# Expert rows that carry their target row and gate, expert outputs scattered inside the expert stage, gate and up products made turned from staged weights, and the output projection moved in TensorE's order

## What was changed

Each expert row becomes 258 values wide: 256 of the row, then the row number it goes back to, then its gate. Rows that only fill a tile carry a row number outside the result. In the expert stage ScalarE multiplies the output with the gate while it copies it out of PSUM, and GpSimd scatters it into the DRAM tensor `routed`, which lies in the order of the tokens; the shared stage reads `routed` with plain loads and VectorE adds it. VectorE copies the gate and up weights of each tile's expert into a staging buffer (the expert number is read into one of its registers), and these are now the stationary operand, so the hidden values come out turned and their own turn goes. The plan of where each output lies goes. The second scatter round of a batch waits for the first, as both use the same two extra columns. In the attention stage the projection of tile t-3 moves from ahead of the weighing loop to behind its first half.

```diff
+        expert_in = nc.dram_tensor("expert_in", [E * EROWS + P, DX], F32, kind="Internal").ap()
+
+        routed = nc.dram_tensor("routed", [2 * B * T, D], F32, kind="Internal").ap()
 
...
-                    sp.wait_ge(s_eturn, p * RING + (r + 1 - RING))
+                    sp.wait_ge(s_target, p * (2 * RING) + 2 * (r + 1 - RING))
...
+            pool.wait_ge(s_const, 11)
+            nc.gpsimd.iota(zero_rows[:, D:D + 1], pattern=[[0, 1]], base=2 * B * T, channel_multiplier=0,
+                           allow_small_or_imprecise_dtypes=True).then_inc(s_const, 1)
+            pool.wait_ge(s_const, 12)
+            nc.gpsimd.dma_start(expert_in[E * EROWS:E * EROWS + P, :], zero_rows[:]).then_inc(s_spare, 16)
...
-                nc.gpsimd.tensor_copy(slot_i[:, q, :, :], slot[:, bass.ds(b * TPB, TPB), :]).then_inc(s_slot_i, 1)
-
-            def scatter(q, ns):
+                nc.gpsimd.tensor_copy(slot_i[:, q, :, :], slot[:]).then_inc(s_slot_i, 1)
+
+            def scatter(b, q, k):
+
+                if k == 0:
+                    pool.wait_ge(s_gates, b + 1)
+                else:
+                    pool.wait_ge(s_scat[q], (b - q) * (TPB * 16) + 16 + TPB * 16)
+                if since(b, 1):
+                    pool.wait_ge(s_next, b)
                 pool.sem_inc(s_held["pool"], 1)
-                for n in ns:
-                    for k in range(2):
-                        nc.gpsimd.indirect_dma_start(
-                            out=expert_in[:, :], out_offset=bass.IndirectOffsetOnAxis(ap=slot_i[:, q, n, k:k + 1], axis=0),
-                            in_=xn2[:, q, n, :], in_offset=None).then_inc(s_scat[q], 16)
+                nc.gpsimd.tensor_copy(xn2[:, q, :, D], row_id[:, k, :]).then_inc(s_meta, 1)
+                nc.gpsimd.tensor_copy(xn2[:, q, :, D + 1], gates[:, :, k]).then_inc(s_meta, 1)
+                pool.wait_ge(s_meta, b * 4 + 2 * k + 2)
+                pool.wait_ge(s_slot_i, b + 1)
+                pool.sem_inc(s_held["pool"], 1)
+                for n in range(TPB):
+                    nc.gpsimd.indirect_dma_start(
+                        out=expert_in[:, :], out_offset=bass.IndirectOffsetOnAxis(ap=slot_i[:, q, n, k:k + 1], axis=0),
+                        in_=xn2[:, q, n, :], in_offset=None).then_inc(s_scat[q], 16)
+                if k == 1:
+                    nc.gpsimd.tensor_tensor(row_id[:], row_id[:], batch_rows[:], ALU.add).then_inc(s_next, 1)
 
...
-                    pool.wait_ge(s_slot_i, B)
-                    scatter(par, range(TPB))
+                    for k in range(2):
+                        scatter(b - 2, par, k)
...
 
+
+            with pool.Fori(0, MT // RING) as p:
+                for r in range(RING):
+
+                    pool.wait_ge(s_y, p * RING + (r + 1))
+                    pool.sem_inc(s_held["pool"], 1)
+                    nc.gpsimd.indirect_dma_start(
+                        out=routed[:, :], out_offset=bass.IndirectOffsetOnAxis(ap=to_row[:, r:r + 1], axis=0),
+                        in_=yout[:, r % (RING // 2), :], in_offset=None,
+                        bounds_check=2 * B * T - 1, oob_is_err=False).then_inc(s_ystore[r], 16)
+
+            def load_routed(b, h):
+                for k in range(2):
+                    src = routed[bass.ds(b * T + k * B * T, T), :]
+                    nc.gpsimd.dma_start(gath[:, h, k, :, :], src.rearrange("(n p) d -> p n d", p=P)).then_inc(s_gath[h], 16)
 
             for r in range(RING):
                 pool.wait_ge(s_ystore[r], MT // RING * 16)
-            with pool.Fori(0, NT // (2 * TPB)) as p:
+            for h in range(2):
+                load_routed(h, h)
+            with pool.Fori(1, NP) as p:
                 for h in range(2):
 
-                    pool.wait_ge(s_gidx, p * 2 + h + 1)
-                    pool.sem_inc(s_held["pool"], 1)
-                    for r in range(TPB):
-                        for k in range(2):
-                            nc.gpsimd.indirect_dma_start(
-                                out=gath[:, h * TPB + r, k, :], out_offset=None, in_=expert_out[:, :],
-                                in_offset=bass.IndirectOffsetOnAxis(ap=gidx[:, h, r, k:k + 1], axis=0)).then_inc(s_gath[h * TPB + r], 16)
+                    pool.wait_ge(s_final, p * 4 + (2 * h - 2))
+                    load_routed(p * 2 + h, h)
 
...
+                    nc.scalar.activation(etanh[:, q, :], guP[q][:, 0:P], ACT.Tanh, scale=0.5).then_inc(s_eact, 1)
                 if live(i, 0, MT):
 
                     act.wait_ge(s_eturn, i + 1)
                     nc.scalar.activation(xinT[:, r % 2], turnP[r % 2][:, 0:D].rearrange("p (c n) -> p c n", c=DC),
                                          ACT.Copy).then_inc(s_eturnc, 1)
-                if live(i, 5, MT):
-                    q = (r - 5) % RING
-                    act.wait_ge(s_y, i - 4)
-                    act.dma_start(expert_out[bass.ds(i * P - 5 * P, P), :], yout[:, q % (RING // 2), :]).then_inc(s_ystore[q], 16)
                 if live(i, 4, MT):
                     q = (r - 4) % RING
                     act.wait_ge(s_ydone, i - 3)
 
                         h = (q + RING // 2) % RING
                         act.wait_ge(s_ystore[h], (i - 4 - RING // 2 - h) * 2 + 16)
-                    nc.scalar.activation(yout[:, q % (RING // 2), :], yP[q % 2][:, 0:D], ACT.Copy).then_inc(s_y, 1)
+                    act.wait_ge(s_target, i * 2 - 6)
+                    nc.scalar.activation(yout[:, q % (RING // 2), :], yP[q % 2][:, 0:D], ACT.Copy,
+                                         scale=to_gate[:, q:q + 1]).then_inc(s_y, 1)
 
             ewalk(act, estep)
...
 
-            then(nc.vector.tensor_tensor(excl, upto, tiles, ALU.subtract))
-            then(nc.vector.scalar_tensor_tensor(out=shift, in0=excl, scalar=float(P), in1=ebase[:], op0=ALU.mult, op1=ALU.subtract))
-
-            then(nc.vector.tensor_copy(shift_step[:, 0:1], shift[:, 0:1]))
-            then(nc.vector.tensor_tensor(shift_step[:, 1:E], shift[:, 1:E], shift[:, 0:E - 1], ALU.subtract))
-            then(nc.vector.tensor_tensor(shifted, slot[:].rearrange("p t k -> p (t k)")[:, :, None].to_broadcast([P, 2 * NT, E]),
-                                         ebase[:, None, :].to_broadcast([P, 2 * NT, E]), ALU.is_ge))
-            then(nc.vector.tensor_tensor(shifted, shifted, shift_step[:, None, :].to_broadcast([P, 2 * NT, E]), ALU.mult))
-            then(nc.vector.tensor_reduce(yrow, shifted, AX_X, ALU.add))
-            then(nc.vector.tensor_tensor(yrow_i.rearrange("p t k -> p (t k)"), yrow,
-                                         slot[:].rearrange("p t k -> p (t k)"), ALU.add))
...
             def estep(i, r):
+                if live(i, 1, MT):
+
+                    q = (r - 1) % 2
+                    if since(i, 3):
+
+                        dve.wait_ge(s_gu, i - 2)
+                    dve.sem_inc(s_held["dve"], 1)
+                    e = dve.value_load(tile_expert[0:1, bass.ds(i - 1, 1)], min_val=0, max_val=E - 1)
+                    for k in range(DC):
+                        nc.vector.tensor_copy(staged[:, q, k, :], Wgu_sb[k][:, bass.ds(e, 1), :]).then_inc(s_staged, 1)
                 if live(i, 2, MT):
                     q = r % 2
-                    g, u = guP[q][:, 0:F], guP[q][:, F:2 * F]
+                    g, u = guP[q][:, 0:P], guP[q][:, P:2 * P]
                     dve.wait_ge(s_eact, i - 1)
                     if since(i, 4):
 
-                        dve.wait_ge(s_ehT, i - 3)
+                        dve.wait_ge(s_ydone, i - 3)
                     nc.vector.scalar_tensor_tensor(out=ehid[:, q, :], in0=etanh[:, q, :], scalar=1.0, in1=g,
                                                    op0=ALU.add, op1=ALU.mult).then_inc(s_eh, 1)
                     dve.wait_ge(s_eh, i * 2 - 3)
                     nc.vector.scalar_tensor_tensor(out=ehid[:, q, :], in0=ehid[:, q, :], scalar=0.5, in1=u,
                                                    op0=ALU.mult, op1=ALU.mult).then_inc(s_eh, 1)
-                if live(i, 3, MT):
-                    q = (r - 3) % 2
-                    dve.wait_ge(s_ehT, i - 2)
-                    if since(i, 5):
-
-                        dve.wait_ge(s_ydone, i - 4)
-                    nc.vector.tensor_copy(ehidT[:, q, :], ehTP[q][:, 0:P]).then_inc(s_ehTc, 1)
-
+                if live(i, 0, MT):
+
+                    q = r % RING
+                    dve.wait_ge(s_eturn, i + 1)
+                    if since(i, RING):
+
+                        dve.wait_ge(s_ystore[q], (i - RING - q) * 2 + 16)
+                    dve.sem_inc(s_held["dve"], 1)
+                    nc.vector.tensor_copy(to_row[:, q:q + 1], xin[:, q, D:D + 1]).then_inc(s_target, 1)
+                    nc.vector.tensor_copy(to_gate[:, q:q + 1], xin[:, q, D + 1:D + 2]).then_inc(s_target, 1)
+
+            dve.wait_ge(s_rowc, B * 2)
+            dve.wait_ge(s_late, LATE_LOADS * 16)
...
-
```

(130 more changed lines are left out.)

45 lines of the change are left out of this document (20 added, 25 removed).

## What the kernel has to compute

```python
def attention(query, mem):                      # query = layernorm(x)
    q, k, v = query @ Wq.T + bq, mem @ Wk.T + bk, mem @ Wv.T + bv
    scores = einsum('btd,bsd->bts', q, k) / sqrt(256)
    scores = where(scores among the 32 largest of the row, scores, -inf)
    return (softmax(scores) @ v) @ Wo.T + bo
def ffn(x):                                     # x = layernorm(x), 8192 x 256
    shared = silu(x @ Sg) * (x @ Su) @ Sd
    probs = softmax(x @ Wr)
    topk_p, topk_i = top_k(probs, 2)
    routed = sum over a token's two experts e of
             (silu(x @ Wg[e]) * (x @ Wu[e]) @ Wd[e]) * topk_p
    return routed + shared
x = x + attention(layernorm(x), ctx)
out = x + ffn(layernorm(x))
```

## The kernel as it stood

| | before |
|---|---|
| time, median of 3 (lowest to highest) | 1613.61 us (1613.57 to 1615.37) |
| profiled execution: its own time / its span | 1610.84 us / 1609.1 us |
| TensorE matmul busy (PE) | 1496.9 us, 93% |
| VectorE busy (DVE) | 1299.2 us, 81% |
| ScalarE busy (ACT) | 842.4 us, 52% |
| GpSimd busy (POOL) | 716.5 us, 45% |
| attention, 200 to 1000 us: PE / DVE busy | 785.48 / 774.59 of 800 us, granted clock 1.00 |
| experts, 1270 to 1310 us: PE / DVE / ACT busy | 37.72 / 17.14 / 20.81 of 40 us, granted clock 1.00 |
| experts, 1270 to 1310 us: POOL busy | 0.00 of 40 us |
| shared stage, 1470 to 1510 us: PE / DVE / POOL busy | 40.00 / 32.03 / 28.61 of 40 us |
| DRAM traffic | 78.42 MB read, 46.14 MB written |

### Profiler output for the unedited kernel

How to read it: one execution, slowest core, us unless ns; L and a number is a source line. 1 busy time by engine, 2 the same in 40 slices (tenths; PEclk the granted TensorE clock), 3 DMA queues, 4 the chain that set the end, 5 groups by cost and what they waited for, 6 DMA issues and landing times.

```text
span 1609.1 us, 30329 instructions
## 1 busy us (share of the span) xinstructions
PE 1496.9 (93%) x8549; PEld 1161.0 (72%) x8550; DVE 1299.2 (81%) x2247; ACT 842.4 (52%) x1609; POOL 716.5 (45%) x930
## 2 busy tenths in 40 slices
PE   6799999999999999999999999986499999989997
PEld 4477877878777787777877778776377777756664
DVE  0999999999999999999999999993444444458877
ACT  3456666665656666666656666653155555521111
POOL 3234354655546555565555655545400000047775
PEclk9899999999999999999999999997699999999999
DMA  5001102012020120211202112024554444334444
GB/s 167 1 1 54 55 14 68 28 55 82 14 68 28 54 81 14 68 38 44 81 14 68 54 31 64 19 61 128 160 159 144 145 145 150 124 91 134 145 134 147
DMA packets 111584, 126.02 MB, mean 78 GB/s; under 512 B 10296, under 2 KB 103279, under 8 KB 111471
## 3 DMA queue, kind: packets, MB, share of 16 engines
q1 hardware_dynamic: 77230, 71.08, 14.5%
q0 software_dynamic: 12352, 33.59, 6.8%
q10 hardware_dynamic: 21888, 19.93, 3.7%
HBM read 78.42 MB, written 46.14 MB: 77 GB/s over the span
## 4 chain that ended last, share of the span: by engine, by line
PE 50%; issue 27%; DVE 18%; POOL 2%; ACT 2%; DVEq 1%; DMA 1%; SPq 0%; ACTq 0%; POOLq 0%
PE scoreP L1192 22%; PE pvP L1282 7%; PE outP L1192 5%; DVE work L1004 5%; PE pvP L1192 4%; PE turnP L1192 4%; DVE work L1015 3%; DVE best L1010 3%; DVE work L967 3%; PE turnP L1235 2%; PE turnP L1410 2%; PE turnP L1276 1%; POOL expert_in L560 1%; PE scoreP L1423 1%; PE turnP L1439 1%
## 5 line engine op out<-in xcount | busy, mean ns | idle before, releaser
L1282 PE MATMUL pvP<-probT,mem 128*128 128x128 f32 (+1 forms) x3328 | 427.0, 276 | 0.0
L1282 PEld LDWEIGHTS pvP<-probT,mem 128*128 128x128 f32 (+1 forms) x3328 | 404.9, 193 | 3.8 <-ACT probT L757 0.2
L1192 PE MATMUL scoreP<-memT,qT 128*128 128x512 f32 (+1 forms) x1024 | 356.0, 500 | 1.7 <-ACT work L734 1.7
L1010 DVE MAX8 best<-work 128x8 f32<-128x1601 f32 x192 | 349.8, 1822 | 9.4 <-DVE work L1004 3.0
L569 POOL TENSOR_TENSOR work<-work 128x1024 f32<-128x1024 f32 (+1 forms) x128 | 220.5, 1744 | 218.0 <-ACT work L768 216.4
L1192 PEld LDWEIGHTS scoreP<-memT,qT 128*128 128x128 f32 x1024 | 188.5, 189 | 146.7 <-issue 123.1
L643 POOL DMA_INDIRECT work<-expert_out,gidx x128 | 126.4, 987 | 327.9 <-issue 308.5
L1015 DVE MATCH_REPLACE8 work<-best,work 128x1601 f32<-128x1601 f32 x128 | 231.8, 1811 | 0.4 <-issue 0.4
L757 ACT ACTIVATE probT<-turnP 128x512 f32<-128x512 f32 (+1 forms) x256 | 124.8, 515 | 142.9 <-PE turnP L1276 142.8
L1091 DVE SCALAR_TENSOR_TENSOR xnT<-xnT,scoreP 128x128 f32<-128x128 f32 x144 | 41.4, 288 | 141.9 <-ACT xnT L824 141.9
L993 DVE MAX8 best<-work 128x8 f32<-128x1601 f32 x64 | 115.9, 1811 | 47.8 <-ACT work L734 47.6
(11 more groups left out here) (169 smaller groups left out, 2282.6 us busy)
## 6 DMA issues: line engine op xcount, KB each, us to landing
mem<-in_ctx_dram SPq DMA_DIRECT2D x16, 1536.0 KB
mem<-expert_in SPq DMA_DIRECT2D x144, 128.0 KB, 2.0
expert_out<-work ACTq DMA_DIRECT2D x144, 128.0 KB, 1.7
res<-in_x_dram SPq DMA_DIRECT2D x16, 512.0 KB, 7.1
out_dram<-res SPq DMA_DIRECT2D x15, 512.0 KB, 3.2
expert_in<-xn,slot_i POOLq DMA_INDIRECT x128, 2.4
memT<-in_L_ffn_Wd_dram SPq DMA_DIRECT2D x2, 1024.0 KB, 8.2
work<-expert_out,gidx POOLq DMA_INDIRECT x128, 2.8
```

What stands on the lines that cost most here:

```text
L1010: nc.vector.max(b8, rest[:, q, :]).then_inc(s_topk, 1)
L1192: mm = pe.matmul(to, lhsT, rhs, start=(n == 0), stop=(n == len(terms) - 1))
L1282: mm = pe.matmul(pvP[:, h * P:(h + 1) * P], mem[0:rows(c), mq, c, h * P:(h + 1) * P], probT[0:rows(c), c, :], start=(c == 0), stop=(c == S ...
```

## Expected

The prediction took TensorE and VectorE, both nearly full, to bound attention, GpSimd's scatters the passage to the experts, TensorE with VectorE about equal the experts, and TensorE the shared stage. +18 +4 -5 -1 gave 1630 us, range 1604 to 1650.

## Timing with the edit

The kernel now needs 5.4% more time.

The changed kernel takes 1702.56 us (1699.7 to 1703.37, median of 4) beside 1614.05 us for the kernel before: the ratio is 1.0544, with a 95% interval of 1.0526 to 1.0562. It is 88.5 us slower; 1630 us was forecast. The span of the profiled execution grew from 1609.1 to 1701.0 us.

A forecast was written before the change was run, and what follows sets the result against it.

The forecast's parts named there:

- Attention, +18 us for moving the projection: Attention stage: the move removes 0.9 us of waits a batch but adds 2.2 us of TensorE idle, about +18 us.
- Between attention and experts, +4 us: GpSimd's last eight scatters split into two rounds: +6 us, less some 2 us as long VectorE steps go.
- Experts, -5 us: Expert stage: TensorE's tile falls from 1.66 to 1.59 us, -10 us; VectorE's estimated 1.5 to 1.8 us leaves -5 us.
- GpSimd's scatters of the expert outputs, about 1.3 us each, not in the way: Expert stage: each scatter takes GpSimd about 1.3 us, beside VectorE's estimated 1.5 to 1.8 us a tile.
- The end, -1 us for a shorter add-up: Shared stage: it stays TensorE's, and a shorter add-up at the end gives -1 us.
- The faster case, about 1602 us: Attention keeps VectorE's pace, so TensorE's new gap costs nothing, and the expert tile falls to 1.59 us; chance of faster 0.23.

## Afterwards

### Why the prediction was wrong

The forecast was 1630 us with a range of 1604 to 1650; the kernel took 1702.56 us. The direction was right and the size was not: +16 us was forecast, +88.5 us came. The failed step is VectorE's time for a tile of the expert stage: 1.5 to 1.8 us were estimated, without a sum behind it, and it was 2.15 us in the loop.

**The main cause** is VectorE's register load of the expert number in every expert tile. The change makes VectorE copy the tile's gate and up weights, and for that it reads the expert number into a register. With that load left out, and every copy, narrow pass and scatter kept, the kernel took 1618.36 us in place of 1702.56 us. With the load go its register arithmetic and the index steps of the copies, so the 84.2 us are the price of them together. The load holds VectorE's in-order queue for 0.71 us or more (0.30 us for the load, 0.19 us for register arithmetic, the rest small steps and gaps; 0.94 us where the load took 0.53), right behind the last copy of one tile and ahead of the first of the next. A tile of the loop then takes 1.95 us of VectorE's queue at the least and 2.15 us on average. At each of the four turns of the loop VectorE pauses about 3 us more, which it doesn't without the load; why is open. The whole stage lasts 313.0 us for 144 tiles in place of 255.9 us before the change and 233.5 us without the load. Before the change VectorE was busy less than half of the stage (17.14 of 40 us), so it had seemed to have room.

Step by step:

- **Attention, +18 us for moving the projection: right, a little low.** The forecast was that the projection had filled the time in which ScalarE copies the first turned group, and that VectorE has too little slack to make up for it. With the projection moved back, the changed kernel took 1683.86 us (1677.4 to 1686.69), 18.7 us less. The new idle time of TensorE is 0.54 us a tile, as forecast (0.55 us), and the removed one 0.9 us a batch. The working gives 19.5 us (15 batches of 1.3 us each), not 18; from the first to the last score products the loss was 25.5 us, of which 1.3 stayed with the projection moved back. That the whole kernel gained 18.7 us, so near the forecast, is in part chance: other stretches of that run were longer, by 2.5 us at the start and 3.4 us at the end of attention. VectorE does not keep the pace up: its busy time falls from 774.59 to 753.29 of 800 us.
- **Between attention and experts, +4 us: mechanism right, size too small.** GpSimd's scatters of the rows now go in two rounds, and the second waits for the first to land. This stretch grew by 10.7 us. The forecast took 2.4 us for the wait, the median from issue to landing before the change; GpSimd stood idle 4.06 and 5.34 us in the last two of these waits, and each time 0.84 us more between its small copies and the next scatter.
- **Experts, -5 us: wrong, +57.1 us.** This is the failed step: VectorE was to need 1.5 to 1.8 us a tile, as much as TensorE, and needed 2.15 us in the loop (1.77 us in most of the first 24 tiles). TensorE's side of it was right and even careful. With the register load left out, a tile takes 1.55 us (1.59 us forecast, 1.66 us before) and the stage 233.5 us, 22.4 us shorter than before the change; some 7 us of that come at the turns of the loop, where TensorE's tile took 4.3 us before and about 2.6 us there. The eight short passes took 0.89 us to the start of the next product, the four long ones 0.87 us; 0.03 us more was forecast. The copies' width was a real part too: with 2 columns in place of 256 the kernel took 1666.91 us, 35.7 us less. What was mis-sized is the register load: it stood in the list of VectorE's added work without a price of its own. From the first staging copy of a tile to the end of its last small copy VectorE took 1.18 us (1263.00 to 1264.18 us after the change); the other 0.77 us or more of a tile are the load, its arithmetic and the steps around them, and no busy time counts them.
- **GpSimd's scatters of the expert outputs, about 1.3 us each, not in the way: nearly right.** GpSimd waits for ScalarE in most tiles (123.5 us in 82 waits from 1190 to 1450 us). But the scatters slow VectorE. With plain stores in their place the kernel took 1687.89 us, 14.7 us less: VectorE's staging copies took 9.6 us less in all, and its register loads 3.8 us less.
- **The end, -1 us for a shorter add-up: right in sign.** The last stretch became 2.7 us shorter; what shortened it was not told apart.
- **The faster case, about 1602 us:** by the forecast's own terms it is 1607 us (1630 without the 18 of attention and with -10 in place of -5 for the experts). It did not come, as attention lost VectorE's pace.

The gains and losses do not add up one by one, as several of them sit in the same queue: without the load TensorE sets the pace, and then the copies are hidden.

The Trainium skill, page "DMA: Bandwidth & Descriptors", section "Latency and other measured facts", states a floor of about 600 ns for a tensor_load, which the compiler amortizes by unrolling four times. The record of the load here is half of that, 306 ns, and with its register steps it is 0.71 us. Loads gathered ahead of several tiles were not tried here. The Trainium skill, page "SBUF — State Buffer", section "SBUF: two separate sides", states that a float32 copy from SBUF to SBUF on VectorE locks GpSimd out of a shared port pair, so that it can't write DMA descriptors, and that of the two engines the one that starts first holds the pair. The traces agree in part: VectorE's copies stretched from 0.29 to as much as 0.59 us where GpSimd scattered, and to 0.39 us at most where it issued plain stores. That the port is what stretched them was not shown.

### What to carry to other kernels

Price every step of an in-order queue, the sequencer's too: a register load in the loop of a 1.66 us tile took 0.71 us and more of VectorE's queue and cost 84 us of the kernel, while the busy shares of the page did not show it. Such a load doesn't cost this everywhere: TensorE reads the same number in every tile as well, and without VectorE's load it kept to 1.55 us a tile. When work moves to an engine that looks half idle, add up its queue per tile from start to start, with the gaps. And before an operation is moved to spare one wait, look at what it hid where it stood: the projection saved 0.9 us of waits a batch and uncovered 0.54 us in every tile.

### What the hardware showed that was not expected

- A body of 24 tiles, written out with constant indices the first time and with a loop register afterwards, runs at two speeds on VectorE: 1.77 us in most of the first 24 tiles of the changed kernel, 1.95 us and more in the loop.
- The turn of that loop left VectorE 2.73 to 3.06 us without a record with the register load in the body, and 0.22 to 0.25 us without it. ScalarE's gap at the same turns was 0.1 us.
- Eight records of 128-column float32 passes, with a new weight block for each two, took 1.05 us from the first start to the last end, of which one record is 0.275 us: 0.11 us from start to start, (1.05 - 0.275) / 7. So they cost TensorE about what four 256-column records cost, and the turn that they spare is a gain. That is why the tile of 1.55 us is shorter than the one of 1.66 us.
- A copy of 2 columns takes 0.20 us where one of 256 columns takes 0.29 us.
